# An expert layer in plain fp32 on halves of the TensorE array

**Trace summary.** How to read it: one execution, slowest core, us unless ns; L and a number is a source line. 1 busy time by engine, 2 the same in 40 slices (tenths; PEclk the granted TensorE clock), 3 DMA queues, 4 the chain that set the end, 5 groups by cost and what they waited for, 6 DMA issues and landing times.

```text
span 588.3 us, 6107 instructions
## 1 busy us (share of the span) xinstructions
PE 450.5 (77%) x1768; PEld 246.9 (42%) x1768; DVE 442.4 (75%) x534; ACT 297.5 (51%) x414; POOL 268.4 (46%) x157
## 2 busy tenths in 40 slices
PE   3997983955978778878787499997766389999920
PEld 1443432312423323333332396684565356656620
DVE  5899996288999999999998552215466658767666
ACT  2776664375455555455553112113413179989821
POOL 2679765005688887688888200000020025545500
PEclk9999896665999999899999655568555589999965
DMA  7631123223200000000000300000000000000001
GB/s 260 218 73 47 45 81 90 85 84 89 81 18 0 0 1 0 0 0 1 1 0 1 73 0 1 1 1 0 1 0 2 0 0 2 0 0 0 0 1 36
DMA packets 26401, 19.03 MB, mean 32 GB/s; under 512 B 6343, under 2 KB 24072, under 8 KB 25992
## 3 DMA queue, kind: packets, MB, share of 16 engines
q1 hardware_dynamic: 26088, 18.19, 10.7%
q10 hardware_dynamic: 288, 0.52, 0.2%
HBM read 9.27 MB, written 0.52 MB: 17 GB/s over the span
## 4 chain that ended last, share of the span: by engine, by line
DVE 33%; issue 31%; PE 13%; POOL 12%; ACT 9%; DMA 1%; SPq 0%; POOLq 0%; DVEq 0%; ACTq 0%
DVE arena L1162 8%; DVE scanbufs L1162 8%; POOL hx L428 7%; DVE ps L1153 6%; ACT arena L552 5%; POOL arena L356 3%; PE ps L810 2%; PE ps L679 2%; PE ps L690 2%; PE ps L750 2%; PE ps L715 1%; DVE arena L1071 1%; PE ps L720 1%; PE ps L746 1%; DVE arena L1148 1%
## 5 line engine op out<-in xcount | busy, mean ns | idle before, releaser
L552 ACT ACTIVATE arena<-arena,Aneg 128x1008 f32<-128x1008 f32 x64 | 72.6, 1137 | 80.6 <-DVE scanbufs L1162 40.4
L403 POOL TENSOR_TENSOR arena<-scanbufs,arena 128x1024 f32<-128x1024 f32 x32 | 74.8, 2360 | 56.3 <-DVE arena L1162 39.2
L428 POOL TENSOR_TENSOR hx<-arena,hx 128x512 fp32r<-128x512 f32 x32 | 41.3, 1290 | 80.4 <-ACT hx L658 80.4
L1162 DVE TENSOR_TENSOR_SCAN arena<-arena,ps 128x1024 f32<-128x1024 f32 x32 | 71.4, 2275 | 0.6
L1162 DVE TENSOR_TENSOR_SCAN scanbufs<-arena,ps 128x1024 f32<-128x1024 f32 x32 | 71.4, 2273 | 0.6
L735 PE MATMUL ps<-arena,sel 96*128 96x512 bf16 x128 | 40.1, 397 | 40.2 <-DVE arena L1162 16.0
L750 PE MATMUL ps<-arena,ident 128*128 128x512 f32 x128 | 61.4, 601 | 0.2 <-POOL arena L403 0.2
L1299 DVE TENSOR_TENSOR arena<-arena,ps 128x512 f32<-128x512 f32 x64 | 43.9, 687 | 19.5 <-ACT arena L647 13.1
L941 PE MATMUL ps<-xs,w1s 128*128 x128 | 53.0, 502 | 2.2 <-DVE arena L1290 2.2
L356 POOL TENSOR_TENSOR arena<-arena 128x512 f32<-128x512 f32 x32 | 41.8, 1309 | 22.8 <-ACT arena L463 22.6
L403 POOL TENSOR_TENSOR h<-scanbufs 128x1024 f32<-128x1024 f32 x16 | 37.7, 2355 | 19.2 <-issue 18.2
(11 more groups left out here) (210 smaller groups left out, 819.8 us busy)
## 6 DMA issues: line engine op xcount, KB each, us to landing
wsel<-arena SPq DMA_DIRECT2D x64, 128.0 KB, 2.2
arena<-in_WrT SPq DMA_DIRECT2D x1, 2048.0 KB, 10.2
scanbufs<-in_points SPq DMA_DIRECT2D x6, 256.0 KB, 4.9
w<-in_w SPq DMA_DIRECT2D x3, 512.0 KB, 5.0
arena<-in_compact SPq DMA_DIRECT2D x4, 256.0 KB, 4.0
arena<-in_x SPq DMA_DIRECT2D x1, 1024.0 KB, 5.0
scanbufs<-in_points ACTq DMA_DIRECT2D x2, 256.0 KB, 3.7
scanbufs<-centered SPq DMA_DIRECT2D x16, 32.0 KB, 1.9
```

What stands on the lines that cost most here:

```text
L403: pool.tensor_tensor(hC[d][k % 2], Ccopy[k % 2], hs[d][k % 2], ALU.mult)\
L428: pool.tensor_tensor(hx[:, n % 4, 1], hg[:, n % 4], hx[:, n % 4, 0].bitcast(F32), ALU.subtract)\
L552: act.activation(dA[d].rearrange("p (b l) -> p b l", l=L)[:, :, lo:lo + L - 1], dl[:, :, lo:lo + L - 1], ACT.Exp, scale=Aneg[:, d, n:n + 1 ...
L1162: dve.tensor_tensor_scan(o, a, x, 0.0, ALU.mult, ALU.add).then_inc(sem(f"scanned{d}"), 1)
```

**Timings so far.**

- median time: 588.81 us
- profiled execution, its time: 590.37 us
- its span in the trace: 588.3 us
- TensorE matmul busy: 450.5 us (77%)
- VectorE busy: 442.4 us (75%)
- ScalarE busy: 297.5 us (51%)
- GpSimd busy: 268.4 us (46%)
- granted TensorE clock, mean: 0.823

**Reference program.**

```python
gate_logits = x @ gate_w + gate_b
topk_vals, topk_idx = jax.lax.top_k(gate_logits, K)          # K = 2
topk_w = jax.nn.softmax(topk_vals, axis=-1)
h = jax.nn.relu(jnp.einsum('bsh,ehf->bsef', x, w1) + b1)     # 64 -> 128, 16 experts
expert_out = jnp.einsum('bsef,efh->bseh', h, w2) + b2        # 128 -> 64
sel = jnp.take_along_axis(expert_out, topk_idx[:, :, :, None], axis=2)
moe = jnp.sum(topk_w[..., None] * sel, axis=2)
```

**Change tried.** The two-part products become single products in fp32. The tokens are put twice into xs, on partitions 0 to 63 and 64 to 127; even experts use the lower half of the array's rows for the first product, odd ones the upper half. The second product of an even expert writes output partitions 0 to 63 and uses the left half of the array's columns, that of an odd expert the right half; the two halves of the sum are folded at the end as before. The gate planes of even and odd experts lie on the two row halves too. Steps are issued in pairs. The splits of w1, w2 and of the gated values go, and so do the loops around the stage: the 64 steps are written out. GpSimd makes the new selection matrix gate_sel.

```diff
-        w1s = sb("w1s", [P, 2, E, HID], F32R)
-        xs = sb("xs", [P, TOK], F32R)
-        w2s = sb("w2s", [HID, E, 2 * D], F32R)
-        hx = sb("hx", [HID, 4, 2, BANK], F32R)
+        xs = sb("xs", [P, TOK])
...
# GpSimd
-            pool.wait_ge(sem("w2_high"), 1)
-            pool.tensor_tensor(w2s[:, :, D:2 * D], w2[:], w2s[:, :, 0:D].bitcast(F32), ALU.subtract)\
-                .then_inc(sem("w2_low"), 1)
-            with pool.Fori(0, CHUNKS // 2) as c2:
-                for n in range(1, 2 * E, 2):
-                    pool.wait_ge(sem("hx_high"), c2 * (2 * E) + (n + 1))
-                    pool.tensor_tensor(hx[:, n % 4, 1], hg[:, n % 4], hx[:, n % 4, 0].bitcast(F32), ALU.subtract)\
-                        .then_inc(sem("low_odd"), 1)
+            pool.tensor_copy(gate_sel, gate_rows[:].unsqueeze(2).broadcast_to([P, E // 2, P]))\
+                .then_inc(sem("gate_sel_ready"), 1)
...
# ScalarE
-                    act.activation(w1s[:, 0], w1[:], ACT.Copy).then_inc(sem("w1_high"), 1)
-                    act.activation(w2s[:, :, 0:D], w2[:], ACT.Copy).then_inc(sem("w2_high"), 1)
...
-                act.activation(hT[:, hs_], banks(4 + 2 * hf, 6 + 2 * hf, D), ACT.Copy).then_inc(sem("hT_c"), 1)
-                act.activation(xs[0:D, hs_], banks(4 + 2 * hf, 6 + 2 * hf, D), ACT.Copy).then_inc(sem("xs_high"), 1)
+                act.activation(xs[0:D, hs_], banks(4 + 2 * hf, 6 + 2 * hf, D), ACT.Copy).then_inc(sem("xs_even"), 1)
...
-                    act.activation(hx[:, n % 4, 0], hg[:, n % 4, :], ACT.Copy).then_inc(sem("hx_high"), 1)
...
+            for n in range(CHUNKS * E):
+                e = n % E
+                act.wait_ge(sem("z_done"), n + 1)
+                if n >= 4:
+                    act.wait_ge(sem("hg_ready"), n - 3)
+                act.activation(hr[:, n % 4, :], ps[:, n % 4, :], ACT.Relu, bias=b1[:, e:e + 1])\
+                   .then_inc(sem("hr_ready"), 1)
...
# TensorE
-                    for part in range(2):
-                        mm = pe.matmul(ps[:, e % 4, :], w1s[:, part, e, :], xs[:, bass.ds(at, BANK)],
-                                       start=(part == 0), stop=(part == 1))
...
-                    pe.matmul(ps[:, 4 + e % 2, :], sel[:, e, :], gate_planes[:, bass.ds(at, BANK)],
-                              start=True, stop=True).then_inc(sem("gate_spread"), 1)
...
-                    for part in range(2):
-                        mm = pe.matmul(ps[:, 6 + n // E, :], w2s[:, e, :], hx[:, e % 4, part, :], start=False,
-                                       stop=(e == E - 1 and part == 1))
...
+            def first(n):
+                r = slice(D * (n % 2), D * (n % 2) + D)
+                if n >= 4:
+                    pe.wait_ge(sem("hr_ready"), n - 3)
+                pe.matmul(ps[:, n % 4, :], w1[r, n % E, :], xs[r, n // E * BANK:(n // E + 1) * BANK],
+                          start=True, stop=True).then_inc(sem("z_done"), 1)
+            def gate(n):
+                if n >= 2:
+                    pe.wait_ge(sem("hg_ready"), n - 1)
+                r = slice(64 * (n % 2), 64 * (n % 2) + 64)
+                pe.matmul(ps[:, 4 + n % 2, :], gate_sel[r, n % E // 2, :], gate_planes[r, n // E * BANK:(n // E + 1) * BANK],
+                          start=True, stop=True).then_inc(sem("gate_spread"), 1)
+            def second(n):
+                e, c = n % E, n // E
+                if e == 0:
+                    if c >= 2:
+                        pe.wait_ge(sem("y_taken"), c - 1)
+                    pe.matmul(ps[:, 6 + c % 2, :], b2[:], gates3T[:, c * BANK:(c + 1) * BANK], start=True, stop=False,
+                              skip_group_check=True)
+                pe.wait_ge(sem("hg_ready"), n + 1)
+                pe.matmul(ps[D * (e % 2):D * (e % 2) + D, 6 + c % 2, :], w2[:, e, :], hg[:, n % 4, :], start=False,
+                          stop=(e >= E - 2), skip_group_check=True).then_inc(sem("second_done"), 1)
+            for n in range(4):
+                first(n)
+            for n in range(2):
+                gate(n)
+            for m in range(0, CHUNKS * E, 2):
+                for n in range(m + 2, min(m + 4, CHUNKS * E)):
                     gate(n)
+                for n in range(m + 4, min(m + 6, CHUNKS * E)):
+                    first(n)
+                for n in range(m, m + 2):
                     second(n)
...
# VectorE
-            dve.tensor_tensor(w1s[:, 1], w1[:], w1s[:, 0].bitcast(F32), ALU.subtract).then_inc(sem("w1_low"), 1)
...
-                dve.tensor_tensor(xs[D:P, hs_], hT[:, hs_], xs[0:D, hs_].bitcast(F32), ALU.subtract)\
-                   .then_inc(sem("xs_low"), 1)
+                dve.tensor_copy(xs[D:P, hs_], banks(4 + 2 * hf, 6 + 2 * hf, D)).then_inc(sem("xs_odd"), 1)
...
-                        dve.tensor_tensor(hx[:, n % 4, 1], hg[:, n % 4], hx[:, n % 4, 0].bitcast(F32), ALU.subtract)\
-                           .then_inc(sem("low_even"), 1)
+            for n in range(CHUNKS * E):
+                dve.wait_ge(sem("hr_ready"), n + 1)
+                dve.wait_ge(sem("gate_spread"), n + 1)
+                if n >= 4:
+                    dve.wait_ge(sem("second_done"), n - 3)
+                dve.tensor_tensor(hg[:, n % 4, :], hr[:, n % 4, :], ps[:, 4 + n % 2, :], ALU.mult)\
+                   .then_inc(sem("hg_ready"), 1)
```

More of the change, by code:

```diff
@@ L35 @@
 GT = TOK // GROUPS
-MOE_LOADS = 11
+MOE_LOADS = 12
 FFN_STEPS = 2 * NL
@@ L98, in bass_vit_tower @@
         w2 = sb("w2", [HID, E, D])
-        b2 = sb("b2", [96, 2 * D])
+        b2 = sb("b2", [P, 2 * D])
+        gate_rows = sb("gate_rows", [P, E // 2])
         fold = sb("fold", [P, D])
@@ L176, in bass_vit_tower @@
         idxf = view(3 * K + 128, [TILES, 8])
-        gates3 = view(4 * K, [TILES, 96])
-        gates3T = view(6 * K, [TOK], 96)
-        gate_planes = view(8 * K, [K], 96).bitcast(BF16)
+        gates3 = view(4 * K, [TILES, P])
+        gates3T = view(6 * K, [TOK])
+        gate_planes = view(8 * K, [K]).bitcast(BF16)
+        gate_sel = view(15 * K, [E // 2, P // 2]).bitcast(BF16)
         hr = view(9 * K, [4, BANK])
@@ L197, in bass_vit_tower @@
             pass
-        w1s = sb("w1s", [P, 2, E, HID], F32R)
-        xs = sb("xs", [P, TOK], F32R)
-        w2s = sb("w2s", [HID, E, 2 * D], F32R)
-        hx = sb("hx", [HID, 4, 2, BANK], F32R)
-        sb("place2", [P, NL * GROUPS * HID - 2 * E * HID - TOK - 2 * E * D - 8 * BANK])
+        xs = sb("xs", [P, TOK])
+        sb("place2", [P, NL * GROUPS * HID - TOK])
         ps = ctx.enter_context(nc.psum_tensor("ps", [P, 8, BANK], F32))
@@ L312, in _ @@
             load(fold[:], "fold", "moe_loaded")
+            load(gate_rows[:], "gate_rows", "moe_loaded")
             load(gamma_all[:], "gamma_all", "moe_loaded")
@@ L420, in _ @@
             pool.memset(gates3, 0.0).then_inc(sem("gates3_cleared"), 1)
-            pool.wait_ge(sem("w2_high"), 1)
-            pool.tensor_tensor(w2s[:, :, D:2 * D], w2[:], w2s[:, :, 0:D].bitcast(F32), ALU.subtract)\
-                .then_inc(sem("w2_low"), 1)
-            with pool.Fori(0, CHUNKS // 2) as c2:
-                for n in range(1, 2 * E, 2):
-                    pool.wait_ge(sem("hx_high"), c2 * (2 * E) + (n + 1))
-                    pool.tensor_tensor(hx[:, n % 4, 1], hg[:, n % 4], hx[:, n % 4, 0].bitcast(F32), ALU.subtract)\
-                        .then_inc(sem("low_odd"), 1)
+            pool.wait_ge(sem("moe_loaded"), MOE_LOADS * 16)
+            pool.tensor_copy(gate_sel, gate_rows[:].unsqueeze(2).broadcast_to([P, E // 2, P]))\
+                .then_inc(sem("gate_sel_ready"), 1)
         @block.scalar
@@ L613, in _ @@
                                    scale=1.0 / math.sqrt(D)).then_inc(sem("probs_ready"), 1)
-                if hf == 0:
-                    act.wait_ge(sem("moe_loaded"), MOE_LOADS * 16)
-                    act.wait_ge(sem("ffn_mm"), FFN_STEPS * 2)
-                    act.activation(w1s[:, 0], w1[:], ACT.Copy).then_inc(sem("w1_high"), 1)
-                    act.activation(w2s[:, :, 0:D], w2[:], ACT.Copy).then_inc(sem("w2_high"), 1)
             for hf in range(2):
@@ L632, in _, with take_y @@
                 act.wait_ge(sem("gates_turned"), hf + 1)
-                act.activation(gates3T[:, hf * HALF:(hf + 1) * HALF], banks(2 * hf, 2 * hf + 2, 96), ACT.Copy)\
+                act.activation(gates3T[:, hf * HALF:(hf + 1) * HALF], banks(2 * hf, 2 * hf + 2), ACT.Copy)\
                    .then_inc(sem("gatesT_ready"), 1)
             act.wait_ge(sem("moe_loaded"), MOE_LOADS * 16)
[L636 to L657, removed]
-                    act.activation(hx[:, n % 4, 0], hg[:, n % 4, :], ACT.Copy).then_inc(sem("hx_high"), 1)
-                    if n == E + 3:
-                        take_y(0)
-                take_y(1)
+            def take_y(c):
+                act.wait_ge(sem("second_done"), (c + 1) * E)
+                act.activation(yT[:, c * BANK:(c + 1) * BANK], ps[:, 6 + c % 2, :], ACT.Copy)\
```

(68 more changed lines are left out.)

**After the run.** New time over old: 0.9852, so faster.

The changed kernel takes 580.17 us (median of 4 runs, 579.68 to 580.99) against 588.88 us for the kernel before on the same chip (588.42 to 589.75): 8.7 us less, a ratio of 0.9852 with a 95% interval of 0.9834 to 0.9870.

A forecast was written before the change was run, and what follows sets the result against it. The prediction took TensorE to bind the changed expert stage, at 82 us against 83.8 set by ScalarE before. 588.8 - 1.8 for the stage - 2.1 ahead of it gave about 584.5; it predicted 584 us, range 574 to 592.

The forecast's parts named there:

- ScalarE sets today's pace, 64 x 1.31 = 83.8 us: Expert stage before the change: one ReLU of 686 ns and one copy of 624 ns a step on ScalarE, over 64 steps.
- With halves TensorE binds: Expert stage after the change: ScalarE and VectorE keep about 46 us, so TensorE's plain fp32 products set the time.
- A pair of steps takes 1.06 + 1.06 + 0.21 = 2.33 us: Expert stage on TensorE: first products, second products and two gate spreads of a pair; 32 pairs make 74.6 us.
- column halves overlap too: Second products on TensorE: column halves run beside each other, read from 32 records of 64 columns in 1.97 us.
- the feared third drain in each pair: Expert stage: gate spreads to first products, or bf16 to fp32, drains TensorE again, 6.7 us, giving 591; slower overall had 0.18.
- The other terms of the stage: Expert stage: four bias products 4.2 us, first wait for ReLU and gating 1.6, end 0.8, low-clock start about 1.
- 2.1 us come back ahead of the experts: Ahead of the expert stage: without GpSimd's w2 split, VectorE's subtraction takes 0.69 us instead of 2.82.

**Why the prediction was right in its direction and small in its size.**

**Main cause.** The forecast was 584 us, a gain of 4.8. The kernel gained 8.7 us (588.9 to 580.2). In single traces 2.3 us of it lie ahead of the experts and 5.8 us in the expert stage, which went from 83.6 to 77.8 us between its first product and the fold of its sums. TensorE set the pace of that stage before and after. The 5.8 us, taken one after another, are these.

- 2.3 us because the 64 steps are one sequence and TensorE no longer runs dry between two rounds of a loop. With this alone the kernel before took 586.6 us.
- 1.7 us because the second products at the end of the stage no longer wait for a copy and a subtraction. With these taken out of all steps as well, and the low part of the gated values left out of the result, it took 584.2 us, at an unchanged 1.17 us a step. The 1.7 us are read from the traces; the times alone leave it between 1.3 and 2.4.
- 1.8 us are left for the change of TensorE's products. They bring a pair of steps from 2.33 to 2.19 us, 32 x 0.14 = 4.5 us; dearer bias products (0.7 us over the four), a longer start (1.4) and a longer end (0.6) take most of it back, by the rows of the two traces. This last share is a difference and was not measured alone.

Within the pair it is not the plain fp32 products that got cheaper. The second products of two steps took 2 x 0.47 = 0.94 us and take 1.01 now; gate spreads and first products together went from 2 x 0.70 = 1.40 to 0.23 + 0.95 = 1.18 us. If a gate spread took as long as the matmul whose removal saved 0.23 us a step (an estimate), the first products went from 0.93 to 0.95 as well, and the pair's gain is that of the two gate spreads, which lie on two row halves now and take 0.23 us together. No run changed the spreads alone.

**ScalarE sets today's pace, 64 x 1.31 = 83.8 us: wrong.** The 1.31 us is the sum of two mean durations, and records of ScalarE overlap. In the trace of the kernel before they stand 0.58 us apart:

```profile
504.92 0.69 ACT L647 ACTIVATE arena<-ps,b 128x512 f32<-128x512 f32 x1
505.50 0.62 ACT L658 ACTIVATE hx<-arena 128x512 fp32r<-128x512 f32 x1
506.08 0.69 ACT L647 ACTIVATE arena<-ps,b 128x512 f32<-128x512 f32 x1
```

That is 1.16 us a step. TensorE's five matmuls took the same, and the runs told which engine led. With ScalarE's copy and all subtractions removed the step stayed at 1.17 us; with one of the five matmuls removed it fell to 1.09. And with a copy a step put back into the changed kernel, ScalarE kept to 1.09 us a step and the kernel took 580.7 us. The product 83.8 met the stage's 83.6 us by luck, and with it the sum had the right base: 64 x 1.165 = 74.6, and 9 us were the start, the changes of chunk, the seam between the two rounds of the loop and the end. The prediction did not look at these in the kernel before, so the seam and the end, 4.0 us together, were missing from its account of where time could be gained.

**With halves TensorE binds: right.** With both first products put on one row half the pair took 3.05 us and the kernel 613.8 us; beside each other the two cost 0.95 us, one alone 0.86.

**A pair of steps takes 1.06 + 1.06 + 0.21 = 2.33 us: too much, and this is the term that made the forecast gain too small.** It measured 0.95 for the first products, 1.01 for the second and 0.23 for two gate spreads, 2.19 us; over 32 pairs that is 4.5 us, about the 4 us by which 584 missed. The 1.06 was read in the likelihood stage, where the row-half pair is followed by full-array products. One product alone is 0.86 us here, so going from row halves to column halves costs about 0.09 us and, if a second product is as long as a first one, going back about 0.15, not 1.06 - 0.86 = 0.2 each. That column halves overlap too came true, but the row it was read from (32 records in 1.97 us) is of products on 64 rows by 64 columns, quarters of the array; the evidence is the changed kernel's own pair of second products, 1.01 us where one first product takes 0.86. From the gate spreads to the first products, which share the row halves, it costs next to nothing, though bf16 gives way to fp32 there (0.23 us from two spreads to the first products), so the feared third drain in each pair, which would have given 591 us, did not come. The Trainium skill states in "TensorEngine Tiling (Array Packing)", Key Properties, that changing the tiling mode, not just the tile, drains the engine; these rows agree that the changes cost something and the step from spreads to products does not.

**The other terms of the stage: right.** Four bias products were put at 4.2 us and measured 4 x 1.06; start and end were put at 3.4 us and measured 77.8 - 32 x 2.19 - 4.2 = 3.5. The adding up slipped a little: the terms make 82.2 us, and 588.8 - 1.8 - 2.1 is 584.9, not 584.5.

**2.1 us come back ahead of the experts: right.** In attention, the two groups of products between which VectorE's subtraction stands started 8.13 us apart before (432.30 and 440.43 us) and 6.00 after (430.02 and 436.02), 2.1 us, of the 2.3 that the stretch lost. Moving GpSimd's subtraction of w2 away in the kernel before brought VectorE's own from 2.82 to 0.69 us too, though that kernel's 588.2 us can't be told from 589.2. The Trainium skill, "SBUF — State Buffer", Who interferes with whom, says that a VectorE instruction with two SBUF inputs contends with a GpSimd instruction that reads SBUF, not with one that only writes it. The traces agree: beside GpSimd's clearing of gates3 the same subtraction takes 0.69 us, beside its subtraction 2.82. By its record GpSimd's copy, which reads SBUF, starts 0.36 us before the 0.69 us are over, and no delay shows.

**What to carry to other kernels.**

Read an engine's pace from start to start of one kind of row in the timeline, not from the sum of mean durations: records overlap, and the sum can match a stage's length by accident. When two engines are both full, take work off one of them to learn which leads; here the runner-up was 0.07 us a step behind. Split a stage into pace, start, seams between loop rounds and end before pricing a change: here the seam and the end gave 4.0 us, the faster pace 4.5 us before its own costs and 1.8 after them. And price each product of a step by itself, since the one that gained need not be the one that the change is about.

**What the runs showed of the hardware that was not expected.**

- Two fp32 products of 512 columns on different row halves took 0.95 us and one after the other on the same half 1.81, so the halves run almost wholly beside each other. Split into a high and a low part, two steps' first products took about as long on the whole array, 0.93 us by the estimate above. The full-array bias product, between row halves and column halves, started 0.95 us after the first products, as the second products do, and took 1.06 us itself.
- TensorE's clock at the start of the experts differed from run to run at nearly the same code, though TensorE had stood idle for the same 2.2 us before the first product (0.50 is the lower of its two levels, 1.2 GHz): granted 0.93 at first and then 0.50 in the kernel before, 0.50 until about 477 us, 6 us into the stage, in the same kernel with GpSimd's subtraction of w2 moved ahead; the two were 1.2 us apart from the first product to the first bias product. In the kernel before as one sequence with one of the five matmuls a step taken out, it fell to 0.50 at the fold of the sums, after TensorE had waited 1.1 and 0.9 us for GpSimd, and the fold took 6.55 us instead of 3.68.
- Stretches with the same work, up to attention, ended up to 2.7 us apart in single traces (402.5 to 405.2 us), a third of the gain of the whole change.
